# A bucket sort on TensorE: placement matmuls with 128 stationary columns, and column counts in three column groups of one PSUM bank

## The edit

The stationary operand of `place` gets 128 columns, where it had 114; the 14 new ones are zero, and the copies out of PSUM take 128 partitions. The three chunks of the counts go to partitions 0, 32 and 64 of one bank, where they had three banks and partitions 0 to 8 each. So one scan does all three chunks, and three small operations in place of one bring the chunks back side by side, twice per batch. The bank is cleared once before the first count.

```diff
-    ROWS = 64 + NB
+    ROWS = P
...
-            restart = sb("restart", [BG, IB, TG], F32, early)
+            restart = sb("restart", [P, IB, TG], F32, early)
...
-            x_run = sb("x_run", [BG, VB * IB, TG], F32, early)
+            x_run = sb("x_run", [P, IB, TG], F32, early)
...
-        cnt_ps = psum[0:BG, VB:2 * VB, 0:IB * TG]
+        CNT = 32 * (VB - 1) + BG
+        cnt_ps = psum[:, VB + 1, 0:IB * TG]
...
-                          (over[:, :], 0.0), (xy[:, :, :, :], 0.0), (osd[:, :, NB:64, :], 0.0), (slots[:, :], 0.0)):
+                          (over[:, :], 0.0), (xy[:, :, :, :], 0.0), (osd[:, :, NB:64, :], 0.0), (osd[:, :, 64 + NB:, :], 0.0),
+                          (slots[:, :], 0.0)):
...
+            step(V.memset(cnt_ps, 0.0))
...
-                for c in range(VB):
-                    V.tensor_tensor_scan(x_run[:, c * IB:(c + 1) * IB, :].rearrange("p i t -> p (i t)"),
-                                         restart[:, :, :].rearrange("p i t -> p (i t)"),
-                                         cnt_ps[:, c, :], 0.0, ALU.mult, ALU.add).then_inc(scanned, 1)
+                V.tensor_tensor_scan(x_run[0:CNT, :, :].rearrange("p i t -> p (i t)"),
+                                     restart[0:CNT, :, :].rearrange("p i t -> p (i t)"),
+                                     cnt_ps[0:CNT, :], 0.0, ALU.mult, ALU.add).then_inc(scanned, 1)
...
-                V.tensor_scalar(over[0:BG, :], x_run[:, :, TG - 1], -float(C), 0.0, ALU.add, ALU.max).then_inc(over_set, 1)
-                V.tensor_scalar(xy[0:BG, b % 2, :, :], x_run[:, :, :], float(CS + P), -float(P), ALU.min, ALU.add).then_inc(x_set, 1)
+                for c in range(VB):
+                    V.tensor_scalar(over[0:BG, c * IB:(c + 1) * IB], x_run[32 * c:32 * c + BG, :, TG - 1], -float(C), 0.0,
+                                    ALU.add, ALU.max).then_inc(over_set, 1)
+                for c in range(VB):
+                    V.tensor_scalar(xy[0:BG, b % 2, c * IB:(c + 1) * IB, :], x_run[32 * c:32 * c + BG, :, :], float(CS + P),
+                                    -float(P), ALU.min, ALU.add).then_inc(x_set, 1)
...
-                    last = mm(cnt_ps[:, c, :], onecol[:, k, :],
+                    last = mm(cnt_ps[32 * c:32 * c + BG, :], onecol[:, k, :],
                               oh[:, q % (LEAD + 1), c * IB:(c + 1) * IB, :].rearrange("p i t -> p (i t)"),
                               start=k == 0, stop=k == BG - 1)
```

More of the change, by code:

```diff
@@ L474, in _ @@
             G.memset(pads[:, :, 2], -1).then_inc(pad_set, 1)
-            pool.wait_ge(consts, 11)
+            pool.wait_ge(consts, 12)
             pool.wait_ge(pad_set, 2)
@@ L596, in _ @@
             transposed(dstT, 1)
-            v.wait_ge(consts, 12)
+            v.wait_ge(consts, 13)
             v.wait_ge(raw_out[1], len(BLOCKS))
@@ L644, in prefixes @@
                     v.sem_inc(scanned, 1)
-                v.wait_ge(scanned, (VB + 1) * (b + 1))
-                V.tensor_scalar(over[0:BG, :], x_run[:, :, TG - 1], -float(C), 0.0, ALU.add, ALU.max).then_inc(over_set, 1)
-                V.tensor_scalar(xy[0:BG, b % 2, :, :], x_run[:, :, :], float(CS + P), -float(P), ALU.min, ALU.add).then_inc(x_set, 1)
+                v.wait_ge(scanned, 2 * (b + 1))
+                for c in range(VB):
[4 more added lines that the diff above has]
+                                    -float(P), ALU.min, ALU.add).then_inc(x_set, 1)
                 v.wait_ge(y_sum, b + 1)
@@ L960, in keep @@
                 A.copy(spill[0:ROWS, q, :], put_ps[0:ROWS, q % 2, C:CS]).then_inc(put_out, 1)
-            act.wait_ge(consts, 12)
+            act.wait_ge(consts, 13)
             spread(0)
@@ L1093, in count @@
                 if k == 0 and b:
-                    pe.wait_ge(scanned, (VB + 1) * b)
+                    pe.wait_ge(scanned, 2 * b)
                 for c in range(VB):
-                    last = mm(cnt_ps[:, c, :], onecol[:, k, :],
+                    last = mm(cnt_ps[32 * c:32 * c + BG, :], onecol[:, k, :],
                               oh[:, q % (LEAD + 1), c * IB:(c + 1) * IB, :].rearrange("p i t -> p (i t)"),
@@ L1102, in overflow @@
             def overflow(b):
-                pe.wait_ge(over_set, b + 1)
+                pe.wait_ge(over_set, VB * (b + 1))
                 mm(y_ps, stri[0:65, 0:65], over[0:65, :]).then_inc(y_sum, 1)
@@ L1108, in rank @@
                 b, k = q // BG, q % BG
-                pe.wait_ge(x_set, b + 1)
+                pe.wait_ge(x_set, VB * (b + 1))
                 pe.wait_ge(y_set, b + 1)
```

## What the kernel has to compute

```python
# N = 6250 nodes of 64 features; src, dst: 206250 edges, drawn at random, sorted by dst
def layer(h):                       # four of them, h is N x 128
    m = concatenate([h[src_or_row], h[dst_or_col]], axis=1)
    m = silu(silu(m @ w1 + b1) @ w2 + b2)
    agg = segment_sum(m, row, num_segments=N)      # row = src
    z = silu(concatenate([h, agg], axis=1) @ m1 + c1) @ m2 + c2
    return h + z
h = x @ W_in + b_in
h = layer(layer(layer(layer(h))))
out = layernorm(x + h @ W_out + b_out)
```

## Baseline

| | before |
|---|---|
| time, median of 3 runs | 4742.83 us (4742.35 to 4744.67) |
| the profiled execution: its own time, its span | 4743.13 us, 4741.2 us |
| busy over the span | PE 4125.9 us (87%), PEld 3444.7 us (73%), DVE 3611.0 us (76%), ACT 1882.5 us (40%) |
| mean granted clock of TensorE | 0.874 |
| 400 to 500 us (sort): busy PE, PEld, DVE, ACT; clock | 94.94, 69.64, 63.42, 4.52 us; 0.55 |
| 600 to 700 us (sort): busy PE, PEld, DVE, ACT; clock | 95.57, 74.06, 64.58, 4.52 us; 0.53 |
| 1000 to 1100 us (first layer): busy PE, PEld, DVE, ACT; clock | 98.97, 86.27, 91.21, 55.64 us; 1.00 |
| chain that ended last | PE 81%, issue 11%, DVE 3% of the span |

### One profiled run, no edit

One profiled execution on the slowest core, in us unless ns is written; L12 is line 12 of the kernel. 1 busy time (PEld: TensorE's weight loads), 2 busy tenths in 40 slices (PEclk: granted clock), 3 DMA queues, 4 the chain that ended last, 5 costly groups with the idle time before them and its releaser, 6 DMA issues.

```text
span 4741.2 us, 152666 instructions
## 1 busy us (share of the span) xinstructions
PE 4125.9 (87%) x61334; PEld 3444.7 (73%) x61934; DVE 3611.0 (76%) x6183; ACT 1882.5 (40%) x3570; POOL 385.8 (8%) x517
## 2 busy tenths in 40 slices
PE   4899995189999994999999948999999489999994
PEld 4577774178888872788888727888887278888872
DVE  3666667389999982899999827999998289999983
ACT  1000000155555542555555424555554245555540
POOL 1000000110000001100000011000000110000000
PEclk8555555599999996999999969999999699999996
DMA  2000000244555531445555314455554145555531
GB/s 57 0 0 0 0 0 8 50 145 152 152 154 152 151 109 44 147 152 152 153 153 151 106 43 143 152 152 152 152 153 111 43 145 154 151 153 152 152 99 27
DMA packets 408932, 512.61 MB, mean 108 GB/s; under 512 B 141932, under 2 KB 199309, under 8 KB 408717
## 3 DMA queue, kind: packets, MB, share of 16 engines
q1 hardware_dynamic: 396917, 501.52, 35.7%
q0 software_dynamic: 7040, 7.10, 1.1%
q10 hardware_dynamic: 4860, 2.48, 0.2%
HBM read 493.12 MB, written 17.82 MB: 108 GB/s over the span
## 4 chain that ended last, share of the span: by engine, by line
PE 81%; issue 11%; DVE 3%; POOL 1%; DMA 1%; ACTq 1%; ACT 0%; POOLq 0%; DVEq 0%; SPq 0%
PE psum L1045 81%; ACTq L926 1%; POOL tab_a L512 1%; POOL tab_b L517 1%; DMA aggT<-in_x_dram 0%; DVE oh L631 0%; DMA spill_g<-dst_table,spill_at 0%; DMA gath<-dst_table,g_idx 0%; DVE a_i L655 0%; DMA records<-rec,pos_i 0%; DVE recv L705 0%; DVE osd L660 0%; POOL gath L496 0%; ACT xT L945 0%; DVE spill_d L698 0%
## 5 line engine op out<-in xcount | busy, mean ns | idle before, releaser
L1045 PE MATMUL psum<-w_sb,s 128*128 128x128 f32 x7208 | 969.5, 275 | 32.8 <-ACT s L1027 1.1
L1010 ACT ACTIVATE msg<-psum 128x512 f32<-128x512 f32 (+1 forms) x1000 | 554.3, 554 | 1079.7 <-PE psum L1045 1079.7
L1045 PE MATMUL psum<-pick,rows 125*64 125x512 bf16 (+1 forms) x6000 | 780.1, 368 | 218.2 <-ACT rows L991 218.2
L1045 PEld LDWEIGHTS psum<-w_sb,s 128*128 128x128 f32 x7208 | 949.1, 192 | 22.1 <-ACT s L1027 1.6
L1045 PEld LDWEIGHTS psum<-pick,tab_b 128*64 128x64 bf16 x36000 | 840.7, 113 | 164.8 <-issue 1.5
L1045 PE MATMUL psum<-pick,tab_b 128*64 128x80 bf16 (+5 forms) x36000 | 859.1, 199 | 0.0
L1045 PE MATMUL psum<-msg,pick_t 128*128 128x192 bf16 x7200 | 816.4, 254 | 12.0 <-DVE msg L848 12.0
L843 DVE TENSOR_TENSOR msg_r<-msg 128x512 f32<-128x512 f32 (+1 forms) x1000 | 636.2, 636 | 202.8 <-ACT msg L1014 191.0
L818 DVE TENSOR_SCALAR pick<-ids_bc,part 128x2048 bf16<-128x2048 bf16 (+1 forms) x1000 | 700.1, 700 | 51.7 <-DMA ids_bc<-dst_rows_d 41.9
L1000 ACT ACTIVATE s<-psum 128x512 f32<-128x512 f32 (+1 forms) x1000 | 556.6, 557 | 323.0 <-PE psum L1045 322.5
L1045 PEld LDWEIGHTS psum<-msg,pick_t 128*128 128x128 bf16 x7200 | 636.9, 147 | 51.2 <-issue 13.3
(11 more groups left out here) (226 smaller groups left out, 2564.9 us busy)
## 6 DMA issues: line engine op xcount, KB each, us to landing
ids_bc<-src_rows_d SPq DMA_DIRECT2D x800, 256.0 KB, 3.1
ids_bc<-dst_rows_d SPq DMA_DIRECT2D x800, 256.0 KB, 3.6
ids_bc<-src_rows_d SPq DMA_DIRECT2D x200, 128.0 KB, 2.7
ids_bc<-dst_rows_d SPq DMA_DIRECT2D x200, 128.0 KB, 3.1
msg<-dst_table SPq DMA_DIRECT2D x216, 32.0 KB, 1.7
src_table<-pick SPq DMA_DIRECT2D x40, 156.2 KB
dst_table<-pick SPq DMA_DIRECT2D x40, 156.2 KB
spill_g<-dst_table,spill_at POOLq DMA_INDIRECT x200, 3.1
```

Of the source, the lines that this page charges most:

```text
L1010: A.activation(msg[:, s, 0:tiles, :].rearrange("p t e -> p (t e)"), z_ps[:, s, 0:tiles * EH], ACT.Silu).then_inc(msg_set, 1)
L1045: return nc.tensor.matmul(o, a, b, start=start, stop=stop)
```

## Forecast, written ahead of the run

The prediction took the sort to be bound by TensorE. Placement's faster loads (110 us) and overlapped counts (40 us), with 2 us from scans against 1 or 2 us of added operations, summed to 150 us: 4593 us, range 4550 to 4640.

## Timing with the edit

The edit saved 0.6% of the run time.

| | before | after |
|---|---|---|
| time, median of 4 runs each | 4743.75 us (4742.35 to 4745.77) | 4710.9 us (4708.98 to 4712.94) |
| the profiled execution: its own time, its span | 4743.13, 4741.2 us | 4709.57, 4707.8 us |
| mean granted clock | 0.874 | 0.869 |
| granted clock, 400 to 500 us | 0.55 | 0.50 |

The ratio is 0.994 (95% interval 0.9922 to 0.9959): faster by 33 us. The forecast was 4593 us with a range of 4550 to 4640, so the direction was right, and the gain was 33 us where 150 were expected.

A forecast was written before the change was run, and what follows sets the result against it.

The forecast's parts named there:

- TensorE binds in the sort, and what it saves there comes off the time.: Sort: TensorE busy about 95 of 100 us; its savings count until VectorE's own 7.5 us per group bind.
- A load of 128 columns is the faster kind.: Placement's weight load: full width instead of 114 columns should cut about 67 ns per matmul.
- A placement steps every 255 ns; at 1.2 GHz its 144 moving columns are 120 ns of that, so its weight load is not hidden.: Placement in the sort: streaming fills 120 of 255 ns, so a faster weight load should shorten the step.
- The 110 us of this term: Placement in the sort: 1620 matmuls, each 67 ns shorter by the faster weight load, save 110 us.
- The layers agree, with 33 ns above streaming behind a full load.: Layers: 192 columns step every 113 ns at full clock, 33 above streaming, which would make placement 187 ns.
- The counts save 40 us.: Sort's counts: three in three column groups take about 0.5 instead of 1.3 us; 54 of them give 40 us.
- Denser work could raise the granted clock.: Beyond the summed gain, a higher TensorE clock could help until VectorE binds near 4550 us.
- The strongest way to slower was a fast load that fails on columns 60 bytes apart.: Placement's osd: fast load fails and counts don't overlap: 20 us more, 4762 us; chance of slower 0.04.

## Review

### Why the prediction was right in its direction and wrong in its size

The main cause of the measured outcome: the gain comes from the counts alone. They went to three column groups of the array and overlapped, and the 129 of them inside the sort's loop went from 61.9 to 25.6 us; with this half alone the kernel took 4712.74 us, with both halves 4710.9 us. The wide stationary operand gave nothing (4742.88 us alone, ratio 1.0003), because each placement matmul was held at 249 ns by the reading of its moving operand, 144 elements that lie 60 bytes apart, at about 1.73 ns each: with these elements side by side the step was 120 ns.

Step by step:

- *TensorE binds in the sort, and what it saves there comes off the time.* This held. The counts and ranks together saved 29.5 us in the loop, its end moved by 28.8 us, and the kernel got 33 us faster. (The turn of a group was put at 11.3 us, though its three terms add up to 11.56; two placements at clock 0.50, at 309.40 and 320.88 us, started 11.48 us apart.)
- *A load of 128 columns is the faster kind.* This held: the load's record went from 281 to 143 ns, also with columns 60 bytes apart. Its size was put at 67 ns a matmul; where the load could show, with the moving elements side by side, 128 columns stepped 85 ns faster than 114 (120 against 205 ns). The Trainium skill (TensorE: Matmul & The Clock Gate, Weight-path perf modes) ties a fast load to exactly 128 weights; the records agree.
- *A placement steps every 255 ns; at 1.2 GHz its 144 moving columns are 120 ns of that, so its weight load is not hidden.* This is the step that failed. (The step itself is 249 ns; 255 counts the tail of the last record.) It read what stands above the streaming time as an unhidden load. The load was hidden behind a slower read: with the load halved, the 30 placements stayed at 7.66 us. With the moving elements side by side and 128 stationary columns they took 3.79 us. With two matmuls of 72 columns for each of 144 they took 7.91 us, so the price goes by the element. The 110 us of this term were 0.
- *The layers agree, with 33 ns above streaming behind a full load.* This was the wrong comparison, and misread. There the 192 moving columns lie side by side. And 113 ns was busy time over count, with a record's tail in each row of eight; in the kernel before one such row is this:

```profile
1051.90 0.88 PE L1045 MATMUL psum<-msg,pick_t 128*128 128x192 bf16 x8
```

Less one record's 0.25 us that is 0.63 us for seven steps, 90 ns each, 10 above the streaming; so the layers spoke for a load that is nearly hidden. The trace of the kernel before had a better comparison, its own placements at the two levels of the clock: nine matmuls in 2 us at 1.00, eighteen in 4 us at 0.50. A step that is the same at both is neither streaming nor a load that follows the clock.
- *The counts save 40 us.* Right mechanism, nearly the right size. It saved 36 us, as only 43 of the 54 groups are counted inside the loop, at 0.84 us each. The first 11 are counted ahead of it, most of them at the pace of VectorE's one-hot operations, and the first rank started only 0.5 us earlier (145.68 instead of 146.20 us). The Trainium skill (TensorE: Matmul & The Clock Gate, Measured speedup vs the span model) gives 2.38 times for three column tiles of 512 columns. The trace agrees: here the span of three counts went from 1.44 to 0.60 us, 2.4 times.
- *Denser work could raise the granted clock.* The opposite came. With overlapped counts the clock in the sort stood at 0.50 where it had been 0.55, and the untouched ranks took 199.5 us where they took 192.7. The overlapped counts alone brought 0.50 too; the wide operand alone left it at 0.53 to 0.59. But with overlapped counts and the moving elements side by side, 128 stationary columns, it stood at 0.64 to 0.70, while TensorE was busy for 47 to 62 us of 100. So the overlap does not always lower it, and why it did here the runs don't show.
- *The strongest way to slower was a fast load that fails on columns 60 bytes apart.* It did not fail: the load took 143 ns on these columns. The suspicion of the 60 bytes was right, but fell on the wrong operand. The stationary operand, read at these steps, showed no price; the moving operand paid.

On the distance of the elements, the Trainium skill (Advanced Engine Details and Errata, SBUF Cachelines) states that SBUF has 16-byte lines and that at least two accesses must hit a line to keep full speed. Elements of 2 bytes at 60-byte steps hit each line once. The runs agree for the moving operand, 249 ns against 120 ns side by side; that the line is 16 bytes long no run here shows. For the stationary operand at the same 60-byte steps they show no such price with 128 columns.

The steps measured for the placement (249 ns with 114 and with 128 stationary columns and 129 ns for 72 moving ones, all at 60-byte steps; 205 and 120 ns side by side) fit one reading, which is argued and not shown by a run of its own: a step is the longer of the read of the moving operand and the load plus the streaming that it does not hide behind. At 60-byte steps the read (249 ns) is longer than either width's load needs; side by side the 114-column load shows (205 ns) and the 128-column load doesn't (120 ns).

### What to carry to other kernels

Before a weight load is blamed for a matmul that steps slower than its columns stream, see how far apart its moving elements lie, and whether its step follows the granted clock: here one that was the same at both levels was set by a read. Count the step from start to start, as busy time over count has the tail of the last record in it. In a case like this one changing the layout of the moving operand comes first, and the width of the stationary operand second: here the width was worth 0 with 60-byte steps and, with elements side by side, 35 us between the medians, 25 of them by the end of the sort. Price the new layout on the engine that writes it, too: VectorE's operation went from 2.41 to 4.66 us, which made VectorE the limit.

### What the runs showed of the hardware that was not expected

- A moving operand of 2-byte elements at 60-byte steps took 249 ns for 144 elements at both levels of TensorE's clock and 129 ns for 72 at clock 0.50, 1.73 and 1.79 ns per element. Side by side, 144 took 120 ns at clock 0.50 (0.83 ns each) and 63 ns at 1.00.
- The stationary operand at the same 60-byte steps costs nothing that shows when it has 128 columns: a step of 120 ns for 144 moving columns at clock 0.50 and of 63 ns at 1.00, behind a load whose record lasts 161 ns on average.
- Overlapping the counts went with a lower clock in a stage in which TensorE was busy for 95 us of 100: 0.50 instead of 0.53 to 0.59, also with this half of the change alone.
- VectorE's comparison of 4320 two-byte elements took 2.41 us with the short operand repeated along the outer dimension and 4.66 us with it repeated along the innermost one:

```profile
L678 DVE TENSOR_TENSOR picks<-iota_m,idx 128x4320 bf16<-128x4320 bf16 x54 | 251.5, 4658 | 1.8
L1051 PE MATMUL psum<-picks,osd 128*128 128x144 bf16 x1620 | 195.9, 316 | 160.5 <-issue 155.8 <-DVE picks L678 4.7
L1051 PEld LDWEIGHTS psum<-picks,osd 128*128 128x128 bf16 x1620 | 184.3, 161 | 190.4 <-issue 190.4
```

These are the groups of the kernel with contiguous `picks` and 128 stationary columns, 130 to 760 us. TensorE idles 160 us before its placements there, since VectorE binds.

- A scan takes the same time on 73 partitions as on 9 (1212 and 1186 ns on average for 510 elements), so one scan replaced three; but it did not move the end, as VectorE then waited longer for TensorE's overflow sum: 34.9 us over five batch boundaries after, 27.7 us before.
